# First attention: rotary queries from the 64-wide latent, in two row tiles, two products at a time

**Profiler page.** The page is one execution under the profiler, slowest core; times in us unless marked ns, Lnnn a source line. Parts: engine busy times, 40 slices in busy tenths (PEclk is TensorE's granted clock), DMA queues, the critical chain, the costliest instruction groups (busy, mean ns, idle before and its releaser), DMA issues. The chain is left out here.

```text
span 2721.0 us, 72168 instructions
## 1 busy us (share of the span) xinstructions
PE 2325.5 (85%) x21404; PEld 1819.9 (67%) x21404; DVE 1863.6 (68%) x8093; ACT 1408.3 (52%) x3365; POOL 1357.8 (50%) x1540
## 2 busy tenths in 40 slices
PE   7999998795999925889998889768978999999986
PEld 5777776463666624757776677657766777777755
DVE  4777776563888843568887689856655767777746
ACT  2444444222666613556665466535546666666614
POOL 4778876002666624367776455423324454445501
PEclk8999999897999967999999899989989999999978
DMA  2000000332000014600000100000000000000001
GB/s 75 3 0 0 0 0 0 84 62 99 2 0 0 0 64 132 192 2 1 0 0 2 40 2 0 0 1 2 0 23 1 2 0 0 0 0 0 0 1 32
DMA packets 44039, 55.98 MB, mean 21 GB/s; under 512 B 6800, under 2 KB 29417, under 8 KB 43564
## 3 DMA queue, kind: packets, MB, share of 16 engines
q1 hardware_dynamic: 41580, 49.37, 6.3%
q0 software_dynamic: 2304, 4.79, 0.5%
HBM read 47.11 MB, written 9.74 MB: 21 GB/s over the span
## 5 line engine op out<-in xcount | busy, mean ns | idle before, releaser
L1110 POOL TENSOR_TENSOR a_sm<-a_sm,a_top 128x512 f32<-128x512 f32 x512 | 523.8, 1042 | 201.8 <-DVE a_top L908 199.9
L1033 ACT ACTIVATE a_pr<-a_sm 128x512 f32<-128x512 f32 x512 | 315.6, 628 | 153.6 <-POOL a_sm L1110 114.5
L908 DVE CUSTOM_DVE_ANT_0 a_sm<-bank,cst 128x128 f32<-128x128 f32 (+1 forms) x1024 | 299.9, 353 | 88.7 <-PE bank L770 84.4
L784 PE MATMUL bank<-cst,a_pr 128*128 128x128 f32 x2304 | 311.4, 277 | 0.8 <-ACT a_pt L1043 0.3
L2935 POOL TENSOR_TENSOR a_pr<-a_sm,a_rden 128x512 f32<-128x512 f32 x192 | 197.3, 1049 | 228.2 <-DVE a_rden L2721 227.8
L784 PEld LDWEIGHTS bank<-cst,a_pr 128*128 128x128 f32 x2304 | 258.6, 142 | 34.2 <-issue 23.0
L1043 ACT ACTIVATE a_pt<-bank 128x512 f32<-128x512 f32 x352 | 200.8, 589 | 142.9 <-PE bank L784 140.3
L916 DVE COPY a_pt<-bank 128x512 f32<-128x512 f32 x224 | 153.5, 685 | 60.5 <-PE bank L784 59.3
L804 PEld LDWEIGHTS bank<-a_pt,a_v 128*32 128x32 f32 x4608 | 119.6, 110 | 99.9 <-issue 89.1
L2695 DVE CUSTOM_DVE_ANT_0 a_sm<-bank,cst 128x256 f32<-128x256 f32 (+1 forms) x512 | 149.8, 353 | 52.5 <-PE bank L2579 45.3
L804 PE MATMUL bank<-a_pt,a_v 128*32 128x128 f32 x4608 | 156.5, 276 | 17.8 <-issue 6.8
(11 more groups left out here) (492 smaller groups left out, 5931.0 us busy)
## 6 DMA issues: line engine op xcount, KB each, us to landing
f_w<-in_l_w SPq DMA_DIRECT2D x40, 256.0 KB, 3.4
f_spread<-gate_rows SPq DMA_DIRECT2D x16, 512.0 KB, 6.9
W<-in_l_w SPq DMA_DIRECT2D x2, 2048.0 KB, 9.7
x_sorted<-in_l_blank SPq DMA_DIRECT2D x4, 660.0 KB, 7.0
f_xin<-x_sorted SPq DMA_DIRECT2D x10, 264.0 KB, 3.2
X<-in_x SPq DMA_DIRECT2D x4, 512.0 KB, 7.2
a_bias<-bias_rows SPq DMA_DIRECT2D x1, 2048.0 KB, 7.9
X<-y_rows SPq DMA_DIRECT2D x8, 256.0 KB, 4.7
```

The costliest lines, as they stand in the source:

```text
L784: mm = pe.transpose(tbank[j % 2][:, c * P:(c + 1) * P], pr[j][:, c * P:(c + 1) * P], ident)
L908: ins = dve.tensor_tensor_reduce(sm[j][:, m * kw:(m + 1) * kw], sbank[j][:, m * kw:(m + 1) * kw], mk, 1.0, 3.0e38, ALU.add, ALU.min, top[: ...
L1033: act.activation(pr[j][:, :], sm[j][:, :], ACT.Exp, scale=-1.0).then_inc(S["probs"], 1)
L1110: pool.tensor_tensor(whole, whole, top[:, qt, a:a + m].unsqueeze(2).to_broadcast([P, m, kw]), ALU.subtract).then_inc(S["shifted"], 1)
```

**Starting point.**

| | us |
|---|---|
| time, median of 3 runs (lowest, highest) | 2719.86 (2719.12, 2722.84) |
| the profiled execution's own time | 2722.79 |
| its span | 2721.0 |
| PE busy in the span | 2325.5 (85%) |
| DVE, ACT, POOL busy | 1863.6, 1408.3, 1357.8 |
| in the stretch 90 to 300 us (210 us, first attention): PE, PEld | 205.44, 162.98 |
| in the same stretch: DVE, ACT, POOL | 155.76, 100.57, 165.50 |
| granted TensorE clock in the same stretch | 1.00 |

**Task.**

```python
def _L0_attn_ref(x, W_kv, g_kv, W_kdec, W_vdec, W_q, W_qdec, W_krope, W_qrope, W_o):
    kv_c = x @ W_kv                      # rank 32
    kv_c = kv_c * rsqrt(mean(kv_c * kv_c) + EPS) * g_kv
    q_c = x @ W_q                        # rank 64
    k_content = heads(kv_c @ W_kdec, 8)
    v = heads(kv_c @ W_vdec, 8)
    q_content = heads(q_c @ W_qdec, 8)
    k_rope = apply_rope(heads(x @ W_krope, 32), cos, sin)
    q_rope = apply_rope(heads(q_c @ W_qrope, 32), cos, sin)
    q, k = concat([q_content, q_rope]), concat([k_content, k_rope])
    attn = softmax(where(causal, q @ k.T / sqrt(40), -inf))
    return (attn @ v) @ W_o
```

**Change tried.** The folded rotary weights are gone. The first step of a sequence has an added product that makes the 64-wide query latent twice, in rows 0 to 63 and rows 64 to 127, and ScalarE copies it out together with the norm. Two rotary query chunks are now four products of 64 rows each: the plain weight in the upper row tile and the half-swapped weight in the lower one, into two banks, so that a bank holds two chunks of one kind. They are issued together, at the place of the first of the two, once both lanes are free, and their two steps are signalled together at the end. VectorE's two multiplications read them one bank each; GpSimd adds both chunks in one instruction of 128 x 512. The order of the steps is changed: the content keys go from place 2 of the first slot to place 0 of the second, and the query pairs stand in the first and second slot.

```diff
-    0: [("l0_kv", 128, 36), ("l0_fold", 64, 1665), ("l0_wkrope", 128, 512), ("l0_wkrot", 128, 512),
+    0: [("l0_kv", 128, 36), ("l0_fold", 64, 641), ("l0_wqq", 128, 128), ("l0_wqr", 128, 512), ("l0_wkrope", 128, 512), ("l0_wkrot", 128, 512),
...
-            pe.matmul(bank[5][:, :], fold["wqT"], fold["wqall"][:, P:], start=True, stop=True).then_inc(folded, 1)
-            pe.matmul(bank[6][:, :], fold["wqT"], fold["wqrot"], start=True, stop=True).then_inc(folded, 1)
-            pe.matmul(bank[7][:, 0:P], fold["wqT"], fold["wqall"][:, 0:P], start=True, stop=True)
+            pe.matmul(bank[7][:, 0:P], fold["wqT"], fold["wqdec"], start=True, stop=True)
...
-            dve.tensor_copy(F["q"][:, P:], bank[5][:, :]).then_inc(folded_out, 1)
-            dve.wait_ge(folded, 2 + CREDIT)
-            dve.tensor_copy(F["qrot"][:, :], bank[6][:, :]).then_inc(folded_out, 1)
-            dve.wait_ge(folded, 3 + CREDIT)
-            dve.tensor_copy(F["q"][:, 0:P], bank[7][:, 0:P])
+            dve.tensor_copy(F["qc"][:, :], bank[7][:, 0:P])
...
+                together = steps.together(j)
+                for k in together:
+                    if not first:
+                        pe.wait_ge(S[steps.out_of(k)], steps.nth_out(seq, k) - 1 + CREDIT)
+                        if k % lanes:
+                            masks_done(i, b * NQ - NQ + k * NQ // NS, 0)
+                    elif k >= len(FIRST):
+                        pe.wait_ge(S[steps.out_of(k)], steps.nth_out(0, k - len(FIRST)) + CREDIT)
                 if j == 0:
                     pe.wait_ge(S["x_copied"], seq + 1 + CREDIT)
-                steps.pe(pe, core, B, S, FIRST[j % len(FIRST)] if first else LANE[j % lanes], j, b % 2, seq).then_inc(S["step_mm"], 1)
+                banks = [FIRST[k % len(FIRST)] if first else LANE[k % lanes] for k in together]
+                if len(together) == 2:
+                    steps.pair(pe, B, S, banks, j, b % 2, seq).then_inc(S["step_mm"], 2)
+                elif together:
+                    steps.pe(pe, core, B, S, banks[0], j, b % 2, seq).then_inc(S["step_mm"], 1)
...
-        self.kinds = ["rms", "cq", "ck"] + ["q", "q", "k", "k"] * 2 + ["v"]
-        self.engine = ["act", "act", "dve"] + ["dve"] * 9
-        self.hd, self.rkv, self.F = hd, rkv, F
+    def __init__(self, hd, rkv, F, wqr):
+        self.kinds = ["rms", "cq", "q", "q", "ck", "k", "q", "q", "k", "k", "k", "v"]
+        self.engine = ["act", "act"] + ["dve"] * 10
...
-            pe.wait_ge(S["rope_added"], 8 * seq + 4 + CREDIT)
+            pe.wait_ge(S["rope_added"], 8 * seq + 6 + CREDIT)
...
+        if self.kinds[j] != "q":
+            return [j]
+        return [j, j + 1] if self.chunk(j) % 2 == 0 else []
...
+            pe.matmul(PRE[:, SEQ:2 * SEQ], weight(core, 0, "l0_wqq"), xs[:, :], start=True, stop=True)
...
+    def pair(self, pe, B, S, banks, j, b, seq):
+        pe.wait_ge(S[self.out_of(0)], self.nth_out(seq, 0) + CREDIT)
+        for k in range(2):
+            c = self.chunk(j + k) * P
+            for upper in range(2):
+                rows = slice(64 * upper, 64 * upper + 64)
+                mm = pe.matmul(banks[upper][:, k * SEQ:(k + 1) * SEQ], self.wqr[rows, c:c + P],
+                               B["rms_latent"][b][rows, 1, :], start=True, stop=True)
+        return mm
...
-            return act.activation(B["rms"][b][:, :], PRE[:, 0:SEQ], ACT.Copy)
+            return act.activation(B["rms_latent"][b][:, :, :].rearrange("p a t -> p (a t)"), PRE[:, :], ACT.Copy)
...
+        half = self.chunk(j) % 2
+        return dve.tensor_tensor(tt[:, :, :], PRE[:, :].rearrange("p (a b) -> p a b", a=2),
+                                 over(core.const("rope32q")[:, half * SEQ:(half + 1) * SEQ], [P, 2, SEQ], 1), ALU.mult)
...
+        if kind == "q" and self.chunk(j) % 2:
+            c = self.chunk(j)
+            pool.wait_ge(S[self.out_of(j - 1)], self.nth_out(seq, j - 1) + CREDIT)
+            pool.wait_ge(S[self.out_of(j)], self.nth_out(seq, j) + CREDIT)
+            pool.tensor_tensor(B["q"][b][:, c - 1:c + 1, :], B["tt"][0][:, :, :], B["tt"][1][:, :, :], ALU.add
+                               ).then_inc(S["rope_added"], 2)
...
+    o["l0_wqq"] = np.concatenate([v["L0_attn_W_q"], v["L0_attn_W_q"]], 1)
+    o["l0_wqr"] = np.concatenate([qr, half_swapped(qr, 16, 32)], 0)
```

More of the change, by code:

```diff
@@ L418, in opening_stage @@
         all_fold, at, fold = weight(core, 0, "l0_fold"), 0, {}
-        for name, rows, cols in (("wqT", 64, 128), ("wqall", 64, 640), ("wqrot", 64, 512), ("wkvT", 32, 128), ("wkdec", 32, 128),
-                                 ("wvdec", 32, 128), ("gkv", 32, 1)):
+        for name, rows, cols in (("wqT", 64, 128), ("wqdec", 64, 128), ("wkvT", 32, 128), ("wkdec", 32, 128), ("wvdec", 32, 128),
+                                 ("gkv", 32, 1)):
             fold[name] = all_fold[0:rows, at:at + cols]
@@ L466, in _ @@
                 pe.wait_ge(x_loaded[g * LOADS // GROUPS], 16 + CREDIT)
-                if g >= 5:
-                    pe.wait_ge(folded_out, g - 4 + CREDIT)
+                if g == GROUPS - 1:
+                    pe.wait_ge(folded_out, 1 + CREDIT)
                 for t in range(G):
@@ L1183, in nth_out, with together @@
         return seq * (self.count // self.lanes) + j // self.lanes + 1
+    def together(self, j):
+        return [j]
     def rank(self, j):
@@ L1309 @@
     lanes = 2
-    def __init__(self, hd, rkv, F):
-        self.kinds = ["rms", "cq", "ck"] + ["q", "q", "k", "k"] * 2 + ["v"]
-        self.engine = ["act", "act", "dve"] + ["dve"] * 9
-        self.hd, self.rkv, self.F = hd, rkv, F
+    def __init__(self, hd, rkv, F, wqr):
+        self.kinds = ["rms", "cq", "q", "q", "ck", "k", "q", "q", "k", "k", "k", "v"]
+        self.engine = ["act", "act"] + ["dve"] * 10
+        self.hd, self.rkv, self.F, self.wqr = hd, rkv, F, wqr
     def alloc(self, sb, sem, B, S):
@@ L1323, in alloc @@
         B["rms_diagonal"] = [sb(f"rms_diagonal{i}", [P, 2, P]) for i in range(2)]
-        B["rms"] = [sb(f"rms{i}", [P, SEQ]) for i in range(2)]
+        B["rms_latent"] = [sb(f"rms_latent{i}", [P, 2, SEQ]) for i in range(2)]
         S["diagonal"] = sem("diagonal")
@@ L1349, in pe @@
         if kind in ("cq", "ck"):
-            w = F["q"][:, 0:P] if kind == "cq" else F["kc"][:, :]
-            return pe.matmul(PRE[:, 0:SEQ], w, xs[:, :], start=True, stop=True)
+            return pe.matmul(PRE[:, 0:SEQ], F["qc" if kind == "cq" else "kc"][:, :], xs[:, :], start=True, stop=True)
         if kind == "v":
@@ L1356, in pe @@
         c = self.chunk(j) * P
[L1357 to L1360, removed]
+        pe.matmul(PRE[:, 0:SEQ], weight(core, 0, "l0_wkrope")[:, c:c + P], xs[:, :], start=True, stop=True)
+        return pe.matmul(PRE[:, SEQ:2 * SEQ], weight(core, 0, "l0_wkrot")[:, c:c + P], xs[:, :], start=True, stop=True)
+    def pair(self, pe, B, S, banks, j, b, seq):
[7 more added lines that the diff above has]
+        return mm
     def act(self, act, core, B, S, PRE, j, b, seq):
         if self.kinds[j] == "rms":
-            return act.activation(B["rms"][b][:, :], PRE[:, 0:SEQ], ACT.Copy)
+            return act.activation(B["rms_latent"][b][:, :, :].rearrange("p a t -> p (a t)"), PRE[:, :], ACT.Copy)
         return act.activation(B["qc"][b][:, :], PRE[:, 0:SEQ], ACT.Copy, scale=-1.0 / math.sqrt(40.0))
@@ L1371, in dve @@
             dve.wait_ge(S["k_ready"], seq + CREDIT)
-            return dve.tensor_tensor(B["ck"][:, 0, :], PRE[:, 0:SEQ], B["rms"][b][:, :], ALU.mult)
+            return dve.tensor_tensor(B["ck"][:, 0, :], PRE[:, 0:SEQ], B["rms_latent"][b][:, 0, :], ALU.mult)
         if kind == "v":
@@ L1378, in dve @@
             return ins
-        return dve.tensor_tensor(B["tt"][self.rank(j) % 2][:, :, :].rearrange("p a b -> p (a b)"), PRE[:, :],
-                                 core.const("rope32" + kind), ALU.mult)
+        tt = B["tt"][self.rank(j) % 2]
+        if kind == "k":
+            return dve.tensor_tensor(tt[:, :, :].rearrange("p a b -> p (a b)"), PRE[:, :], core.const("rope32k"), ALU.mult)
+        half = self.chunk(j) % 2
+        return dve.tensor_tensor(tt[:, :, :], PRE[:, :].rearrange("p (a b) -> p a b", a=2),
+                                 over(core.const("rope32q")[:, half * SEQ:(half + 1) * SEQ], [P, 2, SEQ], 1), ALU.mult)
     def pool(self, pool, core, B, S, j, b, seq):
@@ L1386, in pool @@
             self.spread(pool, core, B["kc"][b][:, :, :], B["ck"][:, 0:1, :], core.const("heads8"), P, 4).then_inc(S["k_ready"], 1)
-        if kind in "qk":
+        if kind == "k":
             pool.wait_ge(S[self.out_of(j)], self.nth_out(seq, j) + CREDIT)
             tt = B["tt"][self.rank(j) % 2]
-            dst = B["q"][b] if kind == "q" else B["kx"][b]
-            pool.tensor_tensor(dst[:, self.chunk(j), :], tt[:, 0, :], tt[:, 1, :], ALU.add).then_inc(S["rope_added"], 1)
```

(9 more changed lines are left out.)

**Predicted.** The prediction took TensorE's products, at full clock, to look like the first attention's bound. 2719.9 + 21 (slots' delay) - 3 (opening), with some delay taken up by TensorE's slack, gave 2735 us, between 2708 and 2747.

**Effect.** New time over old: 1.0081, so slower.

The changed kernel takes 2743.33 us (median of 4 runs, 2739.24 to 2744.73) against 2720.26 us of the kernel before on the same chip (4 runs): a ratio of 1.0081, 95% interval 1.0064 to 1.0098. It is slower by 17 to 27 us. The profiled execution, the fastest of the four, took 2739.24 us.

What follows compares the result with a forecast made beforehand.

Steps and rivals of the forecast that it cites:

- TensorE's saving, 1.3 us a sequence, falls in the second slot: First attention: query chunks' 3.4 us become 1.7, the added latent product costs 0.43; 1.3 us less a sequence, 21 over 16.
- the spread delays the second slot by 0.75 us: Second slot: the 1.9 us spread delays the key chunk's addition, then the last query multiplication; scores at 270.0, not 269.29.
- the order is what costs: First attention: the new order of steps takes more than TensorE's saving of 21 us over 16 sequences.
- the first slot gets 0.6 us longer, because both multiplications start only when the pair is done: First slot: both multiplications wait for all four products and end 0.6 us later than the single one, ahead of the scores.
- the third slot keeps its work: Third slot of each sequence in the first attention: its work is unchanged; no size given.
- the opening wins 3 us: Opening: two wide folding products go, 2.07 us for the first; about 3 us won.
- TensorE's new slack takes up about 3 us of the delays: Attention slots: TensorE's new slack likely takes up some of their delay, bringing the forecast to 2735 us.

**Why the prediction was right in its direction and main cause.**

The forecast was 2735 us, slower, within 2708 to 2747; measured were 2743.33 us against 2720.26. Attention works through 16 sequences of three slots each; a slot is the time from the scores of one quad (a group of four score units) to those of the next, and the next sequence is prepared in steps set in between. The main cause is a new chain in the second slot: the order of the preparation steps puts GpSimd's 1.89 us spread of the content keys (it multiplies them with a mask into a form four times as wide) ahead of the addition of a rotary key chunk, and VectorE's last query multiplication, which needs the buffer that this addition frees, holds up the next scores. Two runs show it. With the key chunk put ahead of the content keys and nothing else changed, the kernel took 2723.24 us (ratio to before 1.0005, 0.9994 to 1.0015). With the order kept and two more buffers, so that nothing waits for the addition, it took 2720.75 us (1.0000, 0.9990 to 1.0009).

The sum of a sequence, 1.19 us longer than before, has three parts. The chain costs 1.21 us in the second slot (9.86 us against 8.65 with the key chunk first). TensorE's shorter work wins 0.60 us there (8.65 against 9.25 before the change). The first slot is 0.57 us longer. So without the chain the change comes out even.

- Step: TensorE's saving, 1.3 us a sequence, falls in the second slot. The place was right, the size too large. Two products of 128 rows start 0.43 us apart, four take 1.72 us; four of 64 rows in two row tiles hold TensorE for 1.06 us, not 0.86. The Trainium skill's "TensorEngine Tiling (Array Packing)", section "Theoretical Speedup", gives up to 2x for a dimension of at most 64; the trace gives 1.6x here. From the second slot's scores to its last transposes TensorE took 7.18 us where it had taken 8.01, 0.83 us less. Of that, 0.60 us reach the scores where the chain is cut, because TensorE then waits 0.55 us for VectorE (0.20 before).
- Step: the spread delays the second slot by 0.75 us. Right in chain and near in size: 9.86 us in place of 9.25, 0.61 us longer. GpSimd ran two subtractions, spread, subtraction and addition without a pause, as the sum had it.
- Step: the order is what costs. With the old folded products and only the new order the kernel took 2738.40 us (1.0061, 1.0044 to 1.0078). Its second slot was 9.89 us, 0.64 longer than before, by the same chain; its first was 0.43 us longer, because a rotary chunk of two products stood where one content product had been. The pairs are not needed for the loss.
- Step: the first slot gets 0.6 us longer, because both multiplications start only when the pair is done. Right in size, only partly in cause. The last multiplication ended 0.70 us later in the slot, and the scores started 0.57 us later. With that multiplication cut to 16 of its 512 columns the slot fell by only 0.23 us. The other 0.34 us are TensorE's: about 0.2 is the pair's excess over the chunk that stood there (1.06 against 0.87 us), about 0.1 is the pair's later start, by the trace just behind ScalarE's copies, and the rest lies in the products next to the pair. This division of the 0.34 us was not tested. "PSUM Bottleneck" in the same page of the Trainium skill says that tiling speeds up TensorE but not the reading out of PSUM. The traces agree: VectorE's multiplications took 0.69 us each before and take 0.69 and 0.63 us now, and they stand one behind the other.
- Step: the third slot keeps its work. Right: 8.93 and 8.94 us.
- Step: the opening wins 3 us. It won 4.65 us up to the first product of attention, but only 1.79 us up to the first scores.
- Step: TensorE's new slack takes up about 3 us of the delays. Wrong: in the second slot TensorE waits 1.63 us for VectorE ahead of the scores, so its slack lies in front of a wait that VectorE ends, and in the first slot TensorE took 0.34 us more and not less. Without this term the sum is 2719.9 + 21 - 3 = 2737.9 us, close to the profiled execution (2739.24); that the median of the four runs lies 4 us above that execution is not explained by its trace.

**What to carry to other kernels.**

When engines run fixed programs and hand buffers to each other, cost a new order of steps by the longest instruction that moves: follow what stands behind it on its engine to the first buffer that somebody waits for. Here one exchange of two neighbouring steps was worth 20 us (2743 against 2723), and brought the kernel with the paired products back to the time of the one before, not below it. Work that is halved on one engine gains only up to the next engine's wait, and two results that become ready together are still read out one after the other; if the next phase waits for the second, issuing them together can cost part of what it saves (0.23 us of the first slot here).

**What the runs showed of the hardware.**

- Four products of 64 rows and 256 columns in two row tiles took 1.06 to 1.07 us of TensorE, whether the program alternated between the tiles or gave them two and two. In both cases the matmul records start in twos, about 0.22 us apart inside the pair, which is the distance of single records in a product of 128 rows: there two tiles give twice the rate. The gain over the whole pair is 1.6x because of its ends: the second two start 0.29 to 0.32 us behind the first (0.32 also in a product of 128 rows ahead of which the weight loads had paused), and the next operation 0.31 us behind the last two.
- GpSimd's addition of two 128 x 512 operands to a third tensor took 1.27 us, the subtraction of a broadcast maximum in place, of the same size, 1.04 us, and an addition of 128 x 256 0.73 us. Joining two additions of the smaller size into one of the larger saved 0.19 us.
